# A fused mixing, routing and expert kernel: x transposed on the chip and the mixing weights made up front

### Which function is being tuned?

```python
# first stage: a 64x64 mixing matrix for each sample, from 8 kernels
att = softmax(mlp(cond))                          # [32, 8]
agg_w = einsum('bk,koi->boi', att, weight)        # [32, 64, 64]
c0 = einsum('boi,bih->boh', agg_w, x) + (att @ bias_k)[:, :, None]
# eight experts, two for each token
logits = einsum('bsh,he->bse', c0, gate_w)
topv, topi = top_k(logits, 2)
x = x + sum over the two experts of softmax(topv) * (c0 @ expert_w[e])
# later stages: a convolution, a dense product and a LoRA mixture
```

### Which lines change?

x is loaded once, each of its 16 tiles into a place of its own (`res`), and not in a transposed copy. TensorE transposes each tile in two halves into one PSUM bank (`turn_x`), and ScalarE copies each half out (`take_turned`). The gate product of eight blocks goes to four groups of 32 output partitions, two blocks in each, and a product with a matrix of zeros and ones (`pick`) adds the groups and turns the result. All mixing matrices (`bd`, now 16) are made ahead of the loop: 64 small products of the kernels with the attention, evicted by ScalarE and VectorE. The loops of the first stage are unrolled; two buffers in place of one take the first expert's weights, and ScalarE rounds them at the end of an iteration in place of its beginning.

```diff
 @sync
+            load_x(0)
             sp.dma_start(ca[:, mlp:CA_W], consts_a[:, mlp:CA_W]).then_inc(s_const, 16)
...
+            load_x(1)
+            for g in range(QUAD):
+                sp.dma_start(kern_sb[g * QP:g * QP + K8, :, :], kern[g, :, :].rearrange("k (o i) -> k o i", o=QO)).then_inc(s_kern, 16)
+            for t in range(2, NT):
+                load_x(t)
+                if t in (3, 5):
+                    load_raw0((t - 3) // 2)
 @scalar
+            def take_turned(it, n):
+                act.wait_ge(s_t, it * 4 + n + 1)
...
+                j, h = divmod(n, 2)
+                act.activation(xt_pair[it % 2][:, 4 * h:4 * h + 4, j, :],
+                               bank[4][:, :].rearrange("p (k m) -> p k m", k=4), ACT.Copy).then_inc(s_xt, 1)
...
+            for n in range(4):
+                take_turned(0, n)
+            act.wait_ge(s_pe0, 7)
+            for g in range(QUAD // 2, QUAD):
                 for b in range(2):
+                    act.activation(*block(g, b), ACT.Copy).then_inc(s_bda, 1)
...
+            for it in range(NT // 2):
+                last = it == NT // 2 - 1
                 if not last:
+                    take_turned(it + 1, 0)
+                take_c0(it, 0)
+                if not last:
+                    for n in range(1, 4):
+                        take_turned(it + 1, n)
+                take_c0(it, 1)
+                round0(it)
 @vector
+            for g in range(QUAD // 2):
+                for b in range(2):
+                    dve.tensor_copy(*block(g, b)).then_inc(s_bdv, 1)
-            def aggregate(ch, it, free):
...
-                ch.link(dve.tensor_tensor(prod, kern.unsqueeze(1).to_broadcast([P, 2, K8, CH]),
-                                          w.unsqueeze(3).to_broadcast([P, 2, K8, CH]), ALU.mult))
-                dve.tensor_reduce(agg[:, :, :], prod.rearrange("p j k o -> p j o k"), AX.X, ALU.add).then_inc(s_agg, 1)
 @tensor
+            def turn_x(it, n):
+                t, h = it * 2 + n // 2, n % 2
...
+                    pe.wait_ge(s_xt, it * 4 + n)
+                for k in range(4):
+                    at = (4 * h + k) * P
+                    mm = pe.transpose(bank[4][:, k * P:(k + 1) * P], x_sb[t][:, at:at + P], ident)
+                mm.then_inc(s_t, 1)
...
+                for k in range(HC):
+                    at = k % QUAD * QP
+                    mm = pe.matmul(bank[6][at:at + E, 0:2 * P], gatec[:, k, :], xt_pair[it % 2][:, k],
+                                   start=(k < QUAD), stop=(k >= HC - QUAD))
...
+            for o in range(QO):
+                for g in range(QUAD):
+                    rows = slice(g * QP, g * QP + K8)
+                    mm = pe.matmul(bank[g][:, o * B:(o + 1) * B],
+                                   kern_sb[rows, o, :],
+                                   att_t[rows, :], start=True, stop=True)
+            mm.then_inc(s_pe0, 1)
+            gate_products(0)
...
+            for it in range(NT // 2):
+                last = it == NT // 2 - 1
+                if not last:
+                    turn_x(it + 1, 0)
+                turn_gate(it)
+                mix(it, 0, 0)
+                mix(it, 0, 1)
+                if not last:
+                    turn_x(it + 1, 1)
+                logits(it)
+                mix(it, 1, 0)
+                if not last:
+                    turn_x(it + 1, 2)
+                mix(it, 1, 1)
+                if not last:
+                    turn_x(it + 1, 3)
+                if it > 0:
+                    lists(it - 1, it == 1, False)
+                if not last:
+                    gate_products(it + 1)
+                ranks(it)
             lists(NT // 2 - 1, False, True)
```

More of the change, by code:

```diff
@@ L39 @@
 LN_EPS = 1e-5
+QUAD = 4
+QP = P // QUAD
+G_AT, L_AT, R_AT = 0, 2 * E, 4 * E
+QO = CH // QUAD
 CREDIT, DMA_CREDIT = 1, 16
@@ L51, in columns @@
     return out, at
-CA, CA_W = columns([("emb", B), ("w0", P), ("w1", P), ("w2", K8), ("b0", 1), ("b1", 1), ("b2", K8),
-                    ("gate", HC * E), ("kern", K8 * CH), ("kbias", K8), ("half", 2), ("ident", P), ("tri", P),
-                    ("ones", P), ("iota", P), ("thr", NT - 1), ("cw", CH), ("fside", CH), ("tok", NT)])
+CA, CA_W = columns([("emb", B), ("w0", P), ("w1", P), ("w2", K8), ("b0", 1), ("b1", 1), ("b2", K8), ("ident", P),
+                    ("gate", HC * E), ("kbias", K8), ("half", 2), ("tri", P), ("ones", P), ("iota", P),
+                    ("thr", NT - 1), ("cw", CH), ("fside", CH), ("tok", NT), ("pick", E)])
 CB, CB_W = columns([("gb1", HG), ("gamma", HG), ("beta", HG), ("gb2", E), ("gw2", E * HG)])
@@ L82, with build @@
 ROW_OF = np.arange(P).reshape(2 * CQ, CP).T.reshape(-1)
-def build(nc, x, x_t, x_ph, consts_a, consts_b, expert_w, conv_w, down_w, lora_b, out):
+def build(nc, x, kern, x_ph, consts_a, consts_b, expert_w, conv_w, down_w, lora_b, out):
     ctx = ExitStack()
@@ L128, in build @@
         w_lo = [w[:, 1] for w in weights]
[L131 to L137, removed]
+        with nc.sbuf_tensor("l_hi", [P, HC, P], F32R) as l_hi:
+            with nc.sbuf_tensor("l_lo", [P, HC, P], F32R) as l_lo:
+                pass
+        bd = sb("bd", [P, NT, P])
         work = sb("work", [P, 8 * H])
@@ L141, in row @@
             return work[:, i * H:(i + n) * H]
[L144 to L147, removed]
+        x_sb = [res[:, t, :] for t in range(NT)]
+        xt_pair = [row(2 * p, 2).rearrange("p (j k m) -> p k j m", j=2, k=HC) for p in range(2)]
         c0_sb = [row(4), row(5)]
-        raw0 = row(6)
+        kern_sb = row(4, 2).rearrange("p (o i) -> p o i", o=QO)
         oh_lo = row(7)[:, 0:4 * P].rearrange("p (m n) -> p m n", m=4)
@@ L163, in build @@
         x1p = [sb(f"x1p_{j}", [P, 2, CQ, MW]) for j in range(2)]
+        raw0 = [row(6), x1p[0][:, :, :, :].rearrange("p b u w -> p (b u w)")[:, 0:H]]
         ctxb = sb("ctxb", [P, B, CH])
+        early = ctxb[:, :, :].rearrange("p n o -> p (n o)")
+        sel = early[:, 0:2 * NT * E].rearrange("p (t e) -> p t e", e=E)
+        cmp = early[:, 2 * P:2 * P + E * (NT - 1)].rearrange("p (e t) -> p e t", e=E)
+        aggb_t = early[:, 4 * P:4 * P + 2 * NT * K8].rearrange("p (t k) -> p t k", k=K8)
+        aggb_q = early[:, 7 * P:7 * P + 2 * NT].rearrange("p (t q) -> p t q", q=2)
+        gt_sb = early[:, 8 * P:10 * P]
+        att_rep = early[0:B, 10 * P:11 * P]
         warm = sb("warm", [P, 2])
@@ L178, in build @@
         attx = scratch[0:B, :].rearrange("p (n k) -> p n k", k=K8)
-        attp = sb("attp", [P, NT * K8])
+        att_t = sb("att_t", [P, B])
         gsum = sb("gsum", [P, E])
         aggb = sb("aggb", [P, NT])
-        agg = sb("agg", [P, 2, CH])
-        bd = [sb(f"bd{j}", [P, P]) for j in range(2)]
-        gt_sb = res[0:E, NT - 6, 0:2 * P]
         g_sb = sb("g_sb", [P, 2 * E])
@@ L248, in build @@
         s_const = sem("s_const")
-        s_x = [[sem(f"s_x_{p}_{j}") for j in range(2)] for p in range(2)]
-        s_xt = [[sem(f"s_xt_{p}_{j}") for j in range(2)] for p in range(2)]
-        s_raw0 = sem("s_raw0")
+        s_kern = sem("s_kern")
+        s_x = [sem(f"s_x_{t}") for t in range(NT)]
+        s_raw0 = [sem(f"s_raw0_{j}") for j in range(2)]
+        s_gred = sem("s_gred")
+        s_rk = sem("s_rk")
+        s_att = sem("s_att")
+        s_t = sem("s_t")
+        s_xt = sem("s_xt")
         s_raw = [sem(f"s_raw_{j}") for j in range(4)]
@@ L261, in build @@
         s_sm = sem("s_sm")
-        s_agg = sem("s_agg")
-        s_bd = [sem(f"s_bd_{j}") for j in range(2)]
+        s_bda = sem("s_bda")
+        s_bdv = sem("s_bdv")
+        s_aggb = sem("s_aggb")
         s_g = sem("s_g")
@@ L355, in slots, with block @@
                         body(g, e, odd, False)
+        def block(g, b):
+            rows = slice(b * CH, (b + 1) * CH)
+            to = bd[rows, :, :].rearrange("i t (c b u) -> i t c b u", b=2, u=CQ)[:, :, g * QUAD:(g + 1) * QUAD, b, :]
+            made = bank[g][rows, :].rearrange("i (c u t b) -> i t c u b", u=CQ, t=NT, b=2)[:, :, :, :, b]
+            return to, made
         def wait_apart(eng, sem_, value):
@@ L369, in _ @@
                 sp.sem_inc(credited, CREDIT)
-            mlp = CA["b2"][1]
+            mlp = CA["ident"][1]
             sp.dma_start(ca[:, 0:mlp], consts_a[:, 0:mlp]).then_inc(s_mlp, 16)
-            sp.dma_start(ca[:, mlp:CA_W], consts_a[:, mlp:CA_W]).then_inc(s_const, 16)
[L375 to L379, removed]
@@ L381, in load_raw0, with load_x @@
-            def load_raw0(k):
-                sp.dma_start(raw0, expert_w[0, k, :, :].rearrange("o p n -> p (o n)")).then_inc(s_raw0, 16)
-            for p in range(2):
-                for j in range(2):
[L386 to L403, removed]
+            def load_x(t):
+                sp.dma_start(x_sb[t], x[tile_rows(t), :]).then_inc(s_x[t], 16)
@@ L405, in phase_a @@
+            for it in range(NT // 2):
+                for j in range(2):
                     sp.wait_ge(s_cev[j], 2 * (it + 1))
```

(229 more changed lines are left out.)

33 lines of the change are left out of this document (16 added, 17 removed).

### What does the profiler show before the change?

How to read it: one execution, slowest core, us unless ns; L and a number is a source line. 1 busy time by engine, 2 the same in 40 slices (tenths; PEclk the granted TensorE clock), 3 DMA queues, 4 the chain that set the end, 5 groups by cost and what they waited for, 6 DMA issues and landing times.

```text
span 874.9 us, 13147 instructions
## 1 busy us (share of the span) xinstructions
PE 827.8 (95%) x4094; PEld 669.3 (77%) x4095; DVE 428.7 (49%) x955; ACT 219.3 (25%) x355; POOL 105.8 (12%) x145
## 2 busy tenths in 40 slices
PE   7787859999999999999999999999999999999985
PEld 4344348888888888888888888878889889889863
DVE  3888855033141513315133142366657656666597
ACT  3424424133342513324233152220001001001100
POOL 1112212111011101011101001121111211200000
PEclk9999969999999999999999999999999999999998
DMA  7988347928273542826337243584653564530048
GB/s 302 338 286 306 125 168 298 401 75 286 84 249 132 197 177 64 284 96 241 131 98 274 83 180 96 183 271 100 145 142 96 136 151 96 125 91 25 0 128 257
DMA packets 63024, 151.29 MB, mean 173 GB/s; under 512 B 7056, under 2 KB 23712, under 8 KB 62880
## 3 DMA queue, kind: packets, MB, share of 16 engines
q1 hardware_dynamic: 42336, 95.51, 33.0%
q0 software_dynamic: 9968, 36.19, 14.0%
q10 hardware_dynamic: 10704, 19.41, 5.9%
HBM read 102.84 MB, written 39.85 MB: 163 GB/s over the span
## 4 chain that ended last, share of the span: by engine, by line
PE 78%; DVE 8%; DMA 6%; issue 3%; ACT 1%; SPq 1%; ACTq 1%; DVEq 0%; POOL 0%; POOLq 0%
PE bank L1238 58%; PE bank L1277 6%; PE bank L1286 3%; PE bank L1229 3%; PE bank L1197 2%; PE bank L1144 2%; DMA work<-in_expert_w 2%; DMA work<-c_scratch,idx 2%; PE bank L1340 1%; DVE work L1124 1%; DVE work L841 1%; DVE work L840 1%; DVE agg L796 1%; DMA work<-y_scratch,pos_c 1%; DVE weights L945 1%
## 5 line engine op out<-in xcount | busy, mean ns | idle before, releaser
L1238 PE MATMUL bank<-weights,l_hi 128*128 128x512 f32 x1696 | 524.4, 390 | 0.0
L1238 PEld LDWEIGHTS bank<-weights,l_hi 128*128 128x128 f32 x1696 | 319.5, 188 | 65.1
L1238 PE MATMUL bank<-weights,l_lo 128*128 128x512 f32 x848 | 336.1, 396 | 1.5 <-DVE l_lo L913 1.5
L1238 PEld LDWEIGHTS bank<-weights,l_lo 128*128 128x128 f32 x848 | 159.9, 189 | 34.3 <-issue 3.0
L913 DVE TENSOR_TENSOR l_lo<-bank,l_hi 128x512 fp32r<-128x512 f32 x37 | 25.6, 692 | 185.5 <-ACT l_hi L681 177.1
L945 DVE TENSOR_TENSOR weights<-work,weights 128x1024 fp32r<-128x1024 f32 x64 | 76.2, 1224 | 50.3 <-ACT weights L692 49.9
L692 ACT ACTIVATE weights<-work 128x1024 fp32r<-128x1024 f32 x64 | 65.0, 1054 | 41.1 <-DMA work<-in_expert_w 23.1
L555 POOL DMA_INDIRECT work<-c_scratch,idx x37 | 40.7, 1100 | 199.4 <-PE bank L1229 198.2
L1277 PE MATMUL bank<-conv_sb,x1p 128*128 128x128 f32 x512 | 59.8, 275 | 1.5 <-DMA x1p<-res 1.5
L1277 PEld LDWEIGHTS bank<-conv_sb,x1p 128*128 128x128 f32 x512 | 58.8, 192 | 1.8 <-DMA x1p<-res 1.7
L918 DVE TENSOR_TENSOR l_lo<-bank,l_hi 128x512 fp32r<-128x512 f32 x37 | 25.6, 692 | 68.7 <-ACT l_hi L686 68.7
(11 more groups left out here) (169 smaller groups left out, 566.1 us busy)
## 6 DMA issues: line engine op xcount, KB each, us to landing
work<-in_expert_w SPq DMA_DIRECT2D x72, 512.0 KB, 6.2
y_scratch<-work ACTq DMA_DIRECT2D x74, 256.0 KB
c_scratch<-work SPq DMA_DIRECT2D x16, 512.0 KB, 4.1
out<-work SPq DMA_DIRECT2D x16, 512.0 KB, 4.2
res<-in_x_ph SPq DMA_DIRECT2D x14, 512.0 KB
x1p<-res SPq DMA_DIRECT2D x112, 64.0 KB
work<-in_x_t SPq DMA_DIRECT2D x8, 512.0 KB, 5.2
work<-in_x SPq DMA_DIRECT2D x8, 512.0 KB, 5.9
```

Source lines behind the costliest of these rows:

```text
L1238: mm = pe.matmul(to[:, :], a[:, k, :], b[:, k, cols * HALF:(cols + 1) * HALF], start=(k == 0 and n == 0), stop=(k == HC - 1 and n == 2))
```

### What were the times without the change?

| | before |
|---|---|
| median of three runs | 877.31 us (876.39 to 877.75) |
| profiled execution, its own time | 876.76 us |
| span in the profile | 874.9 us |
| TensorE busy | 827.8 us (95%) |
| VectorE, ScalarE, GpSimd busy | 428.7, 219.3, 105.8 us |
| read from HBM, written | 102.84 MB, 39.85 MB |

### What did the forecast say?

The prediction took the first stage as the bound, its loop over engines giving way to TensorE's work. 8 us lost ahead of the loop, seven periods of 2.25 us and 2.5 us gained: about 10 us, so 867 us, range 856 to 878.

### What happened to the run time?

New time over old: 0.9871, so faster.

The changed kernel took 865.89 us (863.12 to 868.26), the one before 877.09 us in the same runs (876.39 to 877.75): 11.2 us less, a ratio of 0.9871 with a 95% interval of 0.9839 to 0.9903. The forecast of 867 us held.

A forecast was written before the change was run, and what follows sets the result against it.

The forecast's parts named there:

- The old period is a loop over engines, through the work on the mixing weights.: First stage: routing, weights' product and reduction on VectorE, ScalarE's copies and TensorE's mixing products set about 12.45 us an iteration.
- Then TensorE sets the period, at 10.2 us.: First-stage loop after the change: TensorE's 10.6 us an iteration, gate product cut from 3.55 to 1.3, transposes adding 1.9.
- The column groups run side by side.: Gate product on TensorE in the first-stage loop: four column groups at once take about 1.3 us instead of 3.55.
- strongest way to the other side: Column groups run one after another, period stays 12.4 us, longer preamble lost in full: about 883 us; slower given 0.12.
- The loop starts 8 us later.: Preamble: making all weights first, 64 small products and eight evictions, moves the loop's start from 17.8 to about 26 us.
- The halved loads of x are worth little.: First stage: DMA is 0.65 busy and has room, so halving the loads of x is by itself worth little.
- The last iteration and the tail take 12.5 us instead of 15, a gain of 2.5.: End of first stage: last iteration, without the next tile's work, and the tail take about 12.5 us, not 15.
- seven times 2.25: First-stage loop: seven periods, each forecast to be 2.25 us shorter.

### Why was the prediction right?

The main cause of the 11.2 us gained (877.1 to 865.9 us) is that the first stage ends 10.3 us earlier: the first gather starts at 108.1 us in place of 118.4. Its loop runs at 9.49 us an iteration in place of 12.45, because the mixing weights are no longer made inside it, which leaves TensorE's work as the pace, and because the gate product in column groups makes that work short enough. Of what this gains, 8.8 us are paid back ahead of the loop.

What each step of the forecast came to:

- *The old period is a loop over engines, through the work on the mixing weights.* Right. With that work left out of the kernel before, the period fell to 10.3 us and the gather started 17.9 us earlier, at 100.6 us; that is what the work cost where it stood, with nothing put in its place. In the new order the two VectorE instructions alone (3.1 us) cost less: put back, with TensorE made to wait for them, the kernel took 871.2 us, 5.3 more than the change, at a period of 10.1 us, since VectorE had been idle 2.1 us of each 9.49. Not tested alone are the unrolled loops and the second buffer for the first expert's weights; without the weights' work but with one buffer, the old loop's chain of waits ran through the load into that buffer, so the second one may be needed for a period under 10 us.
- *Then TensorE sets the period, at 10.2 us.* Right engine, size off by 0.7 us: 9.49 us, with TensorE busy 9.05 of it. The forecast started from 10.58 us of TensorE's work, read from two iterations in which the granted clock was 0.93 and one gate product took 5.03 us, but took only 3.55 us out for it. In an iteration of the same kernel at a granted clock of 1.00 TensorE was busy 9.72 us (first row below), and from there the forecast's own steps give 9.72 - 3.55 + 1.3 + 1.9, about 9.4 us. The gate product took 1.10 us, and TensorE waits only 0.44 us an iteration.
- *The column groups run side by side.* Right, and needed: 3.55 us for eight products became 1.10, 3.2 times as fast. With the groups taken back the period was 11.8 us and the kernel took 884.0 us, 18 more than the change and 0.7% (0.5 to 0.9%) slower than before it. That is the forecast's strongest way to the other side, put at 883 us. The Trainium skill's page "TensorE: Matmul & The Clock Gate" (Part 3) gives 2.38 times for three column tiles; four of them here agree with it in kind.
- *The loop starts 8 us later.* Right: mixing begins at 26.6 us in place of 17.8, 8.8 later. On the way there the 64 small products take 6.98 us and the transposes of the first two tiles come on top, while the gate product ahead of the loop fell from 6.22 to 1.82 us.
- *The halved loads of x are worth little.* Right: with 8.4 MB loaded again in the loop, DMA was busy 0.81 in place of 0.45 and the time was 866.3 us.
- *The last iteration and the tail take 12.5 us in place of 15, a gain of 2.5.* Wrong: from the last iteration's first mixing product to the gather it is 15.6 us, and was 15.2. The forecast took the next tile's work on TensorE out of the last iteration, but there the chain of waits runs through VectorE's routing, before and after. And it overlooked that the rounding of the first expert's weights had moved to an iteration's end: GpSimd's subtractions (2.35 us each) now fall on VectorE's copy of the ranks, which stands on the chain to the gather twice, with 2.10 and 1.79 us (0.17 us before, at the end of the tail); before, one such stall lay there, 1.90 us in the rows of ones and zeros for the lists. The Trainium skill's page "SBUF — State Buffer" (Summary) says that VectorE and GpSimd can block each other for an instruction's whole length when they need their shared port; the copy that ends with the subtraction, 2.00 us in the mean, agrees. What the tail would take without these two stalls was not measured.

The rows behind the second and the last of these steps. Before (busy times at clock 1.00, the slow gate product, the one stall in the tail):

```profile
62.05:74.52 12.47, 9.72 (x44) 5.00 (x43) 10.42 (x38) 4.61 (x9) 2.35 (x1) 1.00 0.88 300
```

```profile
85.67 5.03 PE bank L1144 x16
...
105.67 1.90 DVE work L840
```

After (GpSimd's last two subtractions, with the copies at 92.32 and 100.69 us beside them):

```profile
92.05 2.34 POOL L530 TENSOR_TENSOR weights<-work,weights 128x1024 fp32r<-128x1024 f32 x1 [7.14 <-ACT weights L653]
100.12 2.34 POOL L530 TENSOR_TENSOR weights<-x1p,weights 128x1024 fp32r<-128x1024 f32 x1 [5.73 <-ACT weights L653]
```

So the time was forecast well in part by luck: two errors cancel. From the first mixing product of the first iteration to that of the last are now 65.9 us, and were 85.4: 19.5 us gained, where the forecast had seven times 2.25, or 15.75. The tail gave nothing where 2.5 us were expected, and the preamble cost 8.8 instead of 8: 8.8 - 19.5 + 0.4 = -10.3 us, against a forecast of 8 - 15.75 - 2.5, about -10.

### What carries over to other kernels?

Find first what an engine waits for; a shorter step on an engine that waits is worth nothing, and on TensorE it can cost time: the column groups alone made the kernel before 1.2% slower, in the changed kernel they are worth 18 us. When work leaves a loop, price what it costs ahead of the loop (8.8 us here for 19.5) and look up what else moved with it: GpSimd's subtraction, moved to an iteration's end, now holds up VectorE twice in the tail, where no gain was left.

### What did the runs show of the hardware?

- TensorE that stood idle for 3.19 us in each iteration came back at the 1.2 GHz level: two mixing products took 3.78 us in place of 1.98, and 2.5 us less work made the iteration 1.2 us longer. A single wait doesn't settle it: another kernel's mixing products took 3.50 us after a wait of 0.85 us, and those of the kernel before 1.98 us after 0.93.
- A VectorE copy of 128x4 numbers took 2.00 us in the mean of eight, each of them beside a GpSimd subtraction of 128x1024 numbers (2.35 us). With GpSimd idle, in the tail of the kernel before, it took 0.17 us.
- The clock column can mislead at the start. For the changed kernel's first 26.58 us it says 1.00, yet four transposes took 1.11 us there (at 15.07 us), and 0.60 to 0.65 us in the loop:

```profile
0.00:26.58 26.58, 19.58 (x185) 15.11 (x187) 5.31 (x21) 7.91 (x18) 2.29 (x10) 1.00 0.90 291
```

```profile
15.07 1.11 PE L1137 MATMUL bank<-ca,res 128*128 128x128 f32 x4 [0.69 <-ACT work L639]
...
60.13 0.65 PE L1137 MATMUL bank<-ca,res 128*128 128x128 f32 x4
```

The durations point to the 1.2 GHz level; how much of the preamble's 8.8 us this costs wasn't measured.
